# The last layers of most rows computed beside the last tiles, and three warm passes at the end

## What was changed

The rows are split into three parts for the top layers: 0 to 127, 128 to 231, and the last 24. The first part's layer 1 (z1, dense and z2) is done between the slots from two before tile 28 on, in bank X1; its relu and its z2 copy are ScalarE's, its layer 2 stands at the start of tile 29 (also in X1) and its score follows on VectorE in the loop. The second part's z1 and dense products start in tile 30, its z2 products at the end of tile 31, its relu is ScalarE's. The last part's layer 1, the second group's layer 2, its score and the turn stay behind the loop. Three warm passes stand there instead of one.

```diff
--- before.py
+++ after.py
@@ -119,10 +119,12 @@
 
 
 
 BLOCKS = 4
-H1_BANK = [X1, (NS - 6) % RING]
-H2_BANK = [(NS - 3) % RING, (NS - 4) % RING]
-Y_BANK = (NS - 5) % RING
+H1_BANK = [X1, X1, (NS - 4) % RING]
+H2_BANK = [X1, (NS - 5) % RING]
+Y_BANK = (NS - 6) % RING
 
 
 
@@ -139,12 +141,22 @@
 PAIRS_IN = [[0, 1, 2], [3, 4], [5, 6], []]
 
 WARM = 13
-WARM_AT_END = 1
+WARM_AT_END = 3
 
 
 HIGH_W1_AT, LOW_W1_AT = SLOT0[4], SLOT0[5]
 
-LAYER1_AT = [SLOT0[NT - 3] + 2, SLOT0[NT - 2] + 2]
+PARTS = [(0, MR), (MR, (NT - 3) * TR), ((NT - 3) * TR, ROWS_PER_CORE)]
+Z2_TILES, Z2_AT = [NT - 8, NT - 3], [SLOT0[NT - 6] + 8, SLOT0[NT - 1] + 6]
+FIRST_HALF_AT = SLOT0[NT - 4] - 2
+FIRST_RELU_AT = SLOT0[NT - 4] + 7
+FIRST_LAYER2_AT = [SLOT0[NT - 3], SLOT0[NT - 3] + 2]
+FIRST_SCORE_AT = SLOT0[NT - 3] + 6
+SECOND_HALF_AT = SLOT0[NT - 2] + 2
+KNOWN_AT = SLOT0[NT - 1] + 9
+KNOWN_RELU_AT = SLOT0[NT] + 2
 
 
 def plan(stage, at, arg):
@@ -185,8 +197,12 @@
 for t in range(NT):
     plan("relu_x2", min(SLOT0[min(t + 3, NT + 1)], NS), t)
     plan("sum_x2", min(SLOT0[min(t + 3, NT + 1)] + 4, NS), t)
-for m, at in enumerate(LAYER1_AT):
-    plan("layer1_z1", at, m)
+for i, at in enumerate(Z2_AT):
+    plan("copy_z2", at, i)
+for m in range(BLOCKS):
+    plan("layer1", FIRST_HALF_AT + 2 * m, (0, m))
+    plan("layer1", SECOND_HALF_AT + 2 * m, (1, m))
+    plan("layer2", FIRST_LAYER2_AT[m // 2], m)
 
 
 EARLY_GATHERS = 12
@@ -506,11 +522,18 @@
                 wait(act, z2_sum, t - SETS + 1)
                 act.activation(x2r[:, t % SETS, :], lanes[:, t % SETS, 0, :], ACT.Relu).then_inc(x2_set, 1)
 
-            def relu_h1():
-                act.wait_ge(h1_sum, 1)
-                act.activation(h1[:, 0:N1 // 2, :], ps[:, H1_BANK[0], :].rearrange("p (i b) -> p i b", i=N1 // 2),
-                               ACT.Relu).then_inc(h1_set, 1)
+            def copy_z2(i):
+                act.wait_ge(z2_sum, Z2_TILES[i])
+                rows = slice(*PARTS[i])
+                act.copy(z2t[:, rows], ps[:, Z2, rows]).then_inc(z2_set, 1)
+            def relu_h1(k):
+                act.wait_ge(h1_sum, k + 1)
+                r0, r1 = PARTS[k]
+                blocks = ps[:, H1_BANK[k], 0:N1 * (r1 - r0)].rearrange("p (i b) -> p i b", i=N1)
+                act.activation(h1[:, :, r0:r1], blocks, ACT.Relu).then_inc(h1_set, 1)
 
             def keep_tile(g):
 
@@ -554,10 +577,15 @@
                     keep_x0(i)
                 for i in due("relu_x1", s):
                     relu_x1(i)
+                for i in due("copy_z2", s):
+                    copy_z2(i)
+                if s == FIRST_RELU_AT:
+                    relu_h1(0)
+                if s == KNOWN_RELU_AT:
+                    relu_h1(1)
             for t in due("relu_x2", NS):
                 if t < NT - 1:
                     relu_x2(t)
-            relu_h1()
 
         @block.vector
         def _(dve):
@@ -602,7 +630,8 @@
 
             def copy_z2():
                 dve.wait_ge(z2_sum, NT)
-                dve.tensor_copy(z2t[:, :], ps[:, Z2, 0:ROWS_PER_CORE]).then_inc(z2_set, 1)
+                rows = slice(*PARTS[2])
+                dve.tensor_copy(z2t[:, rows], ps[:, Z2, rows]).then_inc(z2_set, 1)
 
             def score(k):
 
@@ -696,6 +725,8 @@
                     low_w1()
                 for i, e in due("multiply", k):
                     multiply(i, e)
+                if k == FIRST_SCORE_AT:
+                    score(0)
                 for i in due("split_x1", k):
                     split_x1(i)
                     sum_x1(i)
@@ -712,11 +743,11 @@
             dve.tensor_scalar(x2r[:, (NT - 1) % SETS, :], own[:, 0, :], 0.0, None, ALU.max).then_inc(x2_set, 1)
             copy_z2()
 
-            dve.wait_ge(h1_sum, 2)
-            half = ps[:, H1_BANK[1], :].rearrange("p (i b) -> p i b", i=N1 // 2)
-            dve.tensor_scalar(h1[:, N1 // 2:N1, :], half, 0.0, None, ALU.max).then_inc(h1_rest_set, 1)
-            for k in range(NM):
-                score(k)
+            dve.wait_ge(h1_sum, 3)
+            r0, r1 = PARTS[2]
+            rest = ps[:, H1_BANK[2], 0:N1 * (r1 - r0)].rearrange("p (i b) -> p i b", i=N1)
+            dve.tensor_scalar(h1[:, :, r0:r1], rest, 0.0, None, ALU.max).then_inc(h1_rest_set, 1)
+            score(1)
             copy_row()
 
         @block.tensor
@@ -769,21 +800,25 @@
                 pe.wait_ge(x2_set, t + 1)
 
                 pe.wait_ge(x0_set, turns)
+                wait(pe, z2_set, sum(t >= n for n in Z2_TILES))
                 pe.matmul(ps[:, Z2, t * TR:(t + 1) * TR], x2r[:, t % SETS, :], ones[:, :], start=True,
                           stop=True).then_inc(z2_sum, 1)
 
-            def first_layer(m):
-                at = m % 2 * ROWS_PER_CORE
-                return ps[:, H1_BANK[m // 2], at:at + ROWS_PER_CORE]
-            def layer1_z1(m):
-                pe.matmul(first_layer(m), wt1s[:, 0, m * P:(m + 1) * P], z1t[:, :], start=(m % 2 == 0), stop=False)
-                pe.matmul(first_layer(m), wt1s[0:DN, 2, m * P:(m + 1) * P], dts[:, :], start=False, stop=False)
-            def layer1_z2(m):
-                mm = pe.matmul(first_layer(m), wt1s[:, 1, m * P:(m + 1) * P], z2t[:, :], start=False, stop=(m % 2 == 1))
-                if m % 2 == 1:
+            def first_layer(k, m):
+                n = PARTS[k][1] - PARTS[k][0]
+                return ps[:, H1_BANK[k], m * n:(m + 1) * n]
+            def layer1_z1(k, m):
+                rows = slice(*PARTS[k])
+                pe.matmul(first_layer(k, m), wt1s[:, 0, m * P:(m + 1) * P], z1t[:, rows], start=(m == 0), stop=False)
+                pe.matmul(first_layer(k, m), wt1s[0:DN, 2, m * P:(m + 1) * P], dts[:, rows], start=False, stop=False)
+            def layer1_z2(k, m):
+                mm = pe.matmul(first_layer(k, m), wt1s[:, 1, m * P:(m + 1) * P], z2t[:, slice(*PARTS[k])], start=False,
+                               stop=(m == N1 - 1))
+                if m == N1 - 1:
                     mm.then_inc(h1_sum, 1)
 
             def layer2_bias(k):
@@ -858,38 +893,50 @@
                     if j == 0:
                         pe.wait_ge(ones_in, 16)
                     sum_x2(j, turns)
-                for m in due("layer1_z1", s):
-                    if m == 0:
+                for k, m in due("layer1", s):
+                    if k == 0 and m == 0:
                         pe.wait_ge(mlp_in, 16 * MLP_LOADS)
                         pe.wait_ge(z1_set, NQ)
-                    layer1_z1(m)
+                        pe.wait_ge(low_set, NQ)
+                        pe.wait_ge(z2_set, 1)
+                    if k == 1 and m == 0:
+                        pe.wait_ge(y_set, 1)
+                    layer1_z1(k, m)
+                    if k == 0:
+                        layer1_z2(0, m)
+                for i in due("layer2", s):
+                    if i == 0:
+                        pe.wait_ge(h1_set, 1)
+                        layer2_bias(0)
+                    layer2(0, i)
+                if s == KNOWN_AT:
+                    pe.wait_ge(z2_set, 2)
+                    for m in range(N1):
+                        layer1_z2(1, m)
 
             wait_consumed(NS - 6)
-            for m in range(len(LAYER1_AT), N1):
-                layer1_z1(m)
             *others, last = due("sum_x2", NS)
             for t in others:
                 sum_x2(t, turns)
-            for k, s in enumerate((NS - 3, NS - 4)):
-                wait_consumed(s)
-                layer2_bias(k)
             wait_consumed(NS - 5)
+            layer2_bias(1)
             keep_warm(WARM_AT_END, 4, Y_BANK)
+            turn_y(0)
+            wait_consumed(NS - 4)
+            for m in range(N1):
+                layer1_z1(2, m)
             sum_x2(last, turns)
 
-            pe.wait_ge(z2_set, 1)
+            pe.wait_ge(z2_set, 3)
             for m in range(N1):
-                layer1_z2(m)
-            pe.wait_ge(h1_set, 1)
-            for k in range(NM):
-                for i in range(N1 // 2):
-                    layer2(k, i)
+                layer1_z2(2, m)
+            pe.wait_ge(h1_set, 2)
             pe.wait_ge(h1_rest_set, 1)
-            for k in range(NM):
-                for i in range(N1 // 2, N1):
-                    layer2(k, i)
-            for k in range(NM):
-                turn_y(k)
+            for i in range(N1):
+                layer2(1, i)
+            turn_y(1)
 
 
 def kernel(**inputs):
```

## The computation

```python
def _cin_layer(x0, xk, W, b):
    out = jnp.einsum('bhd,bmd,shm->bsd', xk, x0, W) + b[None, :, None]
    return jax.nn.relu(out)
...
e = jnp.stack([tbl_f[ids[:, f]] for f in range(39)], axis=1)   # 2048 x 39 x 16
x1 = _cin_layer(e, e, W1, b1)                                  # 2048 x 128 x 16
x2 = _cin_layer(e, x1, W2, b2)                                 # 2048 x 128 x 16
z = jnp.concatenate([x1.sum(axis=-1), x2.sum(axis=-1)], axis=-1)
h = jnp.concatenate([z, dense_ctx], axis=1)                    # 2048 x 272
h = jnp.maximum(h @ W_top1 + b_top1, 0.0)                      # 512 wide
h = jnp.maximum(h @ W_top2 + b_top2, 0.0)                      # 256 wide
y = h @ W_top3
```

## Where the time went without the edit

| | us |
|---|---|
| profiled execution, its own time | 345.48 |
| its span, slowest core (core 3) | 343.6 |
| spans of the 8 cores | 336.5 to 343.6 |
| PE busy | 325.1 |
| DVE busy | 287.8 |
| ACT busy | 238.4 |
| DVE busy from 300 to 310 us | 9.69 of 10 |
| last slot's matmuls start | 327.06 |
| last tile's sum (8 wide) starts | 332.59 |
| output's store is issued | 342.00 |

### One profiled run, no edit

One profiled execution on the slowest core, in us unless ns is written; L12 is line 12 of the kernel. 1 busy time (PEld: TensorE's weight loads), 2 busy tenths in 40 slices (PEclk: granted clock), 3 DMA queues, 4 the chain that ended last, 5 costly groups with the idle time before them and its releaser, 6 DMA issues.

```text
span 343.6 us, 5045 instructions; the slowest of 8 cores (336.5 to 343.6 us)
## 1 busy us (share of the span) xinstructions
PE 325.1 (95%) x1344; PEld 239.0 (70%) x1344; DVE 287.8 (84%) x758; ACT 238.4 (69%) x843; POOL 187.9 (55%) x204
## 2 busy tenths in 40 slices
PE   8789889699799999999999999999999999999997
PEld 3378578477566687667876687668777787777755
DVE  4567999678789978998889888988899889999962
ACT  1342857566468777987787787788798779888930
POOL 6837377535553986679756975697616641111110
PEclk9999999789899999999999999999999999999998
DMA  6704313014016300500032000500040000000000
GB/s 179 236 14 78 73 25 76 5 23 144 3 25 169 120 4 2 149 18 3 1 79 90 2 2 21 146 4 2 11 151 1 4 0 0 0 3 1 0 0 2
DMA packets 13742, 16.01 MB, mean 47 GB/s; under 512 B 3940, under 2 KB 9056, under 8 KB 13713
## 3 DMA queue, kind: packets, MB, share of 16 engines
q1 hardware_dynamic: 10833, 14.99, 14.8%
q0 software_dynamic: 2880, 0.69, 2.7%
HBM read 14.40 MB, written 1.26 MB: 46 GB/s over the span
## 4 chain that ended last, share of the span: by engine, by line
PE 57%; DVE 18%; POOL 10%; ACT 6%; issue 6%; DMA 2%; DVEq 0%; POOLq 0%
PE ps L844 14%; PE ps L848 13%; PE ps L845 12%; PE ps L763 8%; DVE lanes L647 8%; DVE lanes L659 7%; ACT ps L548 5%; POOL pair L436 4%; POOL emb L418 4%; PE ps L744 2%; DMA emb<-table,rows 2%; DVE pair L572 1%; DVE z1t L600 1%; PE ps L785 1%; PE ps L795 1%
## 5 line engine op out<-in xcount | busy, mean ns | idle before, releaser
L548 ACT ACTIVATE ps<-ps,x 128x128 f32<-128x128 f32 x760 | 208.1, 363 | 74.6 <-PE ps L848 68.9
L844 PE MATMUL ps<-w2h,x1h 128*128 128x512 f32 (+1 forms) x320 | 148.1, 463 | 5.1 <-DVE lanes L659 1.7
L659 DVE TENSOR_TENSOR lanes<-ps,lanes 128x512 f32<-128x512 f32 x190 | 130.0, 684 | 16.2 <-ACT ps L548 12.1
L848 PE MATMUL ps<-w2h,x1l 128*128 128x512 f32 (+1 forms) x320 | 124.9, 390 | 0.4 <-DVE x1l L596 0.4
L845 PE MATMUL ps<-w2l,x1h 128*128 128x512 f32 (+1 forms) x320 | 124.5, 389 | 0.0
L418 POOL DMA_INDIRECT emb<-table,rows x90 | 93.0, 1033 | 38.3 <-PE ps L848 19.2
L647 DVE SCALAR_TENSOR_TENSOR lanes<-ps,x,lanes 128x128 f32<-128x128 f32 x360 | 101.4, 343 | 10.4 <-PE ps L848 7.9
L844 PEld LDWEIGHTS ps<-w2h,x1h 128*128 128x128 f32 x320 | 60.9, 190 | 35.3 <-issue 16.4
L449 POOL TENSOR_TENSOR lanes<-lanes 128x256 f32<-128x256 f32 x31 | 22.8, 734 | 91.2 <-DVE lanes L659 91.1
L845 PEld LDWEIGHTS ps<-w2l,x1h 128*128 128x128 f32 x320 | 61.0, 191 | 16.0 <-issue 8.0
L848 PEld LDWEIGHTS ps<-w2h,x1l 128*128 128x128 f32 x320 | 60.6, 189 | 13.3 <-DVE x1l L596 0.7
(11 more groups left out here) (57 smaller groups left out, 139.6 us busy)
## 6 DMA issues: line engine op xcount, KB each, us to landing
fac<-fields SPq DMA_DIRECT2D x30, 234.0 KB
w2f<-w SPq DMA_DIRECT2D x4, 512.0 KB
fac<-fields SPq DMA_DIRECT2D x15, 117.0 KB
emb<-table,rows POOLq DMA_INDIRECT x90
fields<-emb SPq DMA_DIRECT2D x18, 53.6 KB
wt1s<-wt SPq DMA_DIRECT2D x1, 512.0 KB
wt2s<-wt SPq DMA_DIRECT2D x1, 512.0 KB
w2f<-w SPq DMA_DIRECT2D x1, 448.0 KB, 7.1
```

Source lines behind the costliest of these rows:

```text
L548: act.activation(lane, lane, ACT.Copy, scale=x0[:, t, m:m + 1]).then_inc(scaled, 1)
L659: dve.tensor_tensor(own, bank(s), own, ALU.add).then_inc(added, 1)
L844: pe.matmul(dst, hi, w2h[:, w], start=True, stop=False)
L848: pe.matmul(dst, lo, w2h[:, w], start=False, stop=True).then_inc(bank_full, 1)
```

## Measured

Slower: a run takes 3.5% more time than it did.

The changed kernel took 354.71 and 357.62 us (two more executions, of 381.75 and 385.11 us, had one die at a lower granted clock and are left out, as such executions are below), the kernel before 344.25 us (median of 4). The ratio is 1.0348, with a 95% interval of 1.026 to 1.0436: slower by about 12 us. The prediction was 346.1 us, with a range of 342.6 to 348.2.

The account below looks back on a forecast made before the run. TensorE and VectorE were taken as nearly matched in the last four tiles. Last sum about 6.2 us late (loop 5.3, behind it 0.8 to 1.2), 4.4 us saved after: net 1.8 us slower, 346.1 us, range 342.6 to 348.2.

Parts of the forecast that it names:

- The loop: Last four tiles: added TensorE products 10.4 us where 2.3 stood, 2 to 3.3 us into idle time, last bank about 5.3 us later.
- Between the last slot and the last sum: Behind the loop, ahead of the last sum: TensorE work removed and added there nets 0.8 to 1.2 us more.
- its own terms: Ahead of last sum: blocks 2.3 us, bias 0.5 go; two warm passes at most 2.1, turn and 24-wide products about 2 come.
- Behind the last sum: Last sum to the end: smaller z2, second layer and relu cut 11.0 us to about 6.6 us, 4.4 us saved.
- its two named savings: After the last sum: four z2 products from 3.68 to about 0.9 us, second layer from 3.62 to 1.8 us.

## Afterwards

### Why the prediction was too low

The direction was forecast and the size was not: 1.8 us slower was said, about 12 us was measured. The main cause of the outcome is that all TensorE work ahead of the last tile's sum is done in its order in the program, one thing after the other, and work and waits ahead of that sum became 11.9 us longer: it starts at 58.9 in place of 47.0 us behind the start of the last chunk's first-layer relu (the last point at which both kernels are alike, and the one that all times below are counted from). The last tile's x2 had been ready since 52.6 us. The work moved out of the end gave back only 1.1 us, so the store of the output came 10.8 us later on the slowest core. The rest of the 12 us isn't traced; cores reach the common point between 277.9 and 285.6 us in the two kernels' traces, and the whole time contains that.

**The loop: right in kind, a little small.** The prediction priced the added products at 10.4 us in place of 2.3 and expected 5.3 us of delay, since VectorE left TensorE at most 3.3 us idle. The rows of the changed kernel bear the prices out: a 128-wide block took 0.97 us (288.84 to 289.81) and layer 2 2.08 us (1.41 + 0.67), the 104-wide parts 0.69 us a block and 0.81 us for all of z2, 9.5 us in all, and some 0.1 us for each restart of a slot behind them. The delay was 6.1 us, so of some 8 us added about 2 fitted into idle time, the low end of the 2 to 3.3 us that the prediction allowed. With three quarters of these products left out, and every operation of ScalarE and VectorE kept, 5.6 us of it went away. That shows that TensorE's products are the cause of these 5.6 us and not the copies and relus.

The Trainium skill says (TensorE: Matmul & The Clock Gate, LDWEIGHTS) that a weight load costs by its columns and not by its rows. The trace agrees: the loads of the 17-row dense part took 182 ns, those of the 128-row z1 part 189 ns, and a load of these weights is there for each part of the batch rows, however few rows the part has (188 ns for the z1 part's load ahead of a 24-wide product).

**Between the last slot and the last sum: the step that failed.** The prediction added up what TensorE has to do there and came to 0.8 to 1.2 us more (its own terms allow 1.3). It was 5.8 us more:

| us, TensorE in its order | before | after |
|---|---|---|
| two wide blocks (before); wait for tile 30 (after) | 2.4 | 2.2 |
| sum of tile 30 | 0.3 | 0.3 |
| bias | 1.1 | 0.6 |
| warm passes | 1.0 | 4.5 |
| turn | none | 0.3 |
| eight 24-wide products | none | 2.6 |
| sum | 4.7 | 10.5 |

Three terms were wrong. First, the two wide blocks had been covering a wait: tile 30's x2 is ready 1.6 us behind the last slot before and 2.1 us after. The prediction subtracted the two blocks of layer 1 as 2.3 us saved, but the wait beneath them stayed, so nearly nothing was saved (2.2 us stand where 2.4 stood). Second, TensorE now stood idle for 2.0 us, and behind that wait the granted clock fell to the lower level: three passes took 4.5 us, 3.5 more than the one before, where the prediction had at most 2.1 us for two more. Third, the turn and the eight 24-wide products took 2.95 us at full clock (340.10 to 343.05 us on the slowest core), where the prediction had about 2 us; a 24-wide product costs 0.33 us there, hardly less than the 0.36 us of a 128-wide one in the loop. With the same passes moved ahead of tile 30's sum, into the wait, the three took 2.57 us on all eight cores and the last sum came 4.1 us earlier: 2.2 us of wait filled and 1.9 us of clock. With one pass instead of three and the wait left in, the last sum came only 0.8 us earlier, because the narrow products then ran at the lower clock: on the slowest core 4.9 us, not 2.95, from the turn to the last sum.

The Trainium skill says (TensorE: Matmul & The Clock Gate, Part 1) that the array's clock has two levels and that it is activity that lifts it to the upper one. The trace agrees on the levels, 0.5 and 1.0 in the stretches of the slowest core. Its stretches also show the fall behind the wait of 2.0 us.

**Behind the last sum: a quarter of it on most cores.** The prediction took the stretch from 11.0 to 6.6 us, 4.4 us saved, priced at full clock (its two named savings alone, 2.8 and 1.8 us, come to 4.6). Counted to the store, as the rows let one count, it went from 9.4 to 6.9 us on two cores and to 8.0 to 8.4 us on six. On those six the four narrow z2 products took 1.9 us, where 0.9 was priced (on the two whose clock was still 1.00 there, 1.07), and layer 2's four 256-wide ones 3.46 to 3.75 us, where 1.8 was priced: as much as eight had taken before (3.62 us on the slowest core), because they ran at the lower clock (0.50 to 0.56, before 1.00). Halving the work at half the clock saves nothing. The step that failed here is pricing both at full clock, for which the prediction gave no reason. In the kernel before, three warm passes instead of one did keep the clock up from the passes through layer 2 on seven of eight cores (z2 products 1.99 us in place of 3.3 to 3.8), but they cost 1.7 us and the store came at the same time.

**The two costs are separate.** With three quarters of the loop's added products left out and the passes moved into the wait, the store came 57.4 us behind the common point (median of the cores), against 67.2 us for the change and 56.4 us for the kernel before, and alone the two had given 6.6 and 4.3 us.

### What to carry to other kernels

Before work is moved off the end into a loop, add up the loop's idle time on the engine that would take it; here 2 us of 8 fitted, and the rest moved the end one for one. Read each instruction taken out of a tail for the wait that it covers, and put filler (here the warm passes, wide products whose result nobody reads) ahead of a wait of the engine and not behind it: the same three passes cost 4.5 us behind the wait, and 0.4 us more than the wait itself when they stood in it. A saving priced at full clock is to be priced again at the lower one: here four 256-wide products took 3.75 us where eight had taken 3.62.

### What the runs showed of the hardware

Behind a wait of 2.0 us the granted clock fell just ahead of the wide passes or under them (51.3 to 52.5 us behind the common point), on all eight cores of the changed kernel; in or behind a wait of 1.7 us (with three quarters of the loop's added products left out) on six of eight. Having recovered, it fell again behind the narrow products, at 58.5 to 59.3 us on six cores (the last sum starts at 58.9) and at 61.5 to 61.7 us on two. Such a wait isn't needed for a fall: in the kernel before, where TensorE waits at most 0.5 us at a time there, the clock fell at 47.5 to 48.5 us on seven cores, right behind the last sum, and on one core at 46.0 us, ahead of the warm pass, which moved that core's last sum by 1.0 us. A single 512-wide pass, placed right ahead of the last sum and behind 2.6 us of 24-wide products, didn't prevent the second fall on any core, not even on the three where it ran wholly at full clock, while in the kernel before three in a row behind 256-wide work did on seven of eight. Which of the two differences matters, the number of passes or the work ahead of them, wasn't tried and stays open. At full clock a pair of 24-wide products (z1 and dense) took 0.66 us, a 128-wide pair 0.72 us: a fifth of the columns saved a twelfth of the time.
